# Gate stage of a two-layer network on eight cores: order of the copies, scans and small products

## The chip, the cores and the metric

The kernel runs on the 8 cores of one Trainium2 chip, every core with the same program on other data, and nothing is exchanged between them. The metric is the device time in microseconds of the slowest core. TensorE (PE in the profile) multiplies, VectorE (DVE), ScalarE (ACT) and GpSimd (POOL) work elementwise, SyncE (SP) issues the DMAs.

## The reference

Two parts, one after the other, for four sequences of 1024 tokens. The first is a memory layer; only its start matters here:

```python
k = _causal_dwconv(hidden @ Wk.T, ckw, ckb)      # v, q the same way
alpha = (jax.nn.sigmoid(hidden @ aW.T + ab) * 0.1).mean(-1)
eta = (jax.nn.sigmoid(hidden @ eW.T + eb) * 0.9 + 0.05).mean(-1)
theta = (jax.nn.softplus(hidden @ tW.T + tb) * LR).mean(-1)
def step(carry, xs):
    Sm = et[:, None] * Sm - tt[:, None] * gt
    Wm = (1.0 - at[:, None]) * Wm + Sm
...
out = out * jax.lax.rsqrt(jnp.mean(out * out, -1, keepdims=True) + EPS) * norm_g
gate = hidden @ gW.T + gb
return out * gate
```

Gradients `gt` are taken chunk by chunk (64 tokens) at the chunk's first state. The second part, six layers of local attention and feed-forward, takes over 80% of the time.

## The kernel before

Each core works on half a sequence (640 tokens that it stores, 384 before them that only feed the state, set to zero for a first half by the factor `live`). Four functions run one after the other, each a block of five instruction queues, with a barrier of all engines between: `load_and_norm` (0 to 12 us), `gates` (12.3 to 36.8), `chunks` (to 124) and `stream` (to the end). Inside a block the order on each engine is the order in the source, and semaphores tie the engines together.

`gates` prepares everything the chunk stage reads:

- Two projections (L329 gates, L331 keys, values and queries) for 1024 tokens in two halves. ScalarE takes the sigmoid of alpha and eta (L361), copies the others into `cin` (L364), and builds softplus of theta as max(x, 0) + log(1 + exp(-abs x)): abs (L366), x (L367), a function table load (L368), exp (L370), log (L372); VectorE adds (L434), and clears the dead tokens by `live` (L437).
- The causal convolution on VectorE: four taps (L418, L421 twice, L426), the last one first for keys and values (`turned`), later for queries.
- Means over the 32 rows of alpha and eta by products with 1/32 (L336) into the PSUM regions R2 and R4; ScalarE copies them out as `keep` and `eta` (L375, L377).
- Two scans along the tokens on VectorE (L449 `momentum_mix`, L451 `mix`), each chunk restarted through small copies and memsets (L442 to L446). The second needs the first and `keep`.
- Keys and values turned to one token per partition on TensorE (L353) by a unit matrix `turn`, which had a 65th column of 1/32 that gave the mean rate of the token too; ScalarE copies the halves out (L384) and scales the rate (L386).
- The output gate: weights `gwT` and bias `gbb` times `norm_g` on VectorE (L413), product (L343), addition (L431). GpSimd clears `keys_t` (L316, L317), in two halves of partitions, and at the end multiplies rate and mix (L322, L323). The last on ScalarE are four copies out of `mix` (L392 to L395) and the load of the sigmoid's table (L397).

Line numbers are those of the kernel before where nothing else is said.

Of the kernel before, what the change touches and what calls it, by code (L numbers as in the profile page):

```python
# [71 lines left out]
def network(nc, a, out):  # L72

    z = Shapes(a["Wqkv"], a["Wo"], a["q_scale"], a["W2"], a["mW1T"])
    with ExitStack() as ctx:
# [34 lines left out]
        with ExitStack() as memory:  # L110
            def msb(name, shape, dt=F32):
                return memory.enter_context(nc.sbuf_tensor(name, shape, dt))
            m = dict(
                hT=msb("hT", [P, SEQ]),

                turned=msb("turned", [3 * z.D, SEQ]),
                values=msb("values", [z.D, SEQ]), queries=msb("queries", [z.D, SEQ]),
                queries_a=msb("queries_a", [z.D, STREAM]), queries_b=msb("queries_b", [z.D, STREAM]),
                decay=msb("decay", [z.D, STREAM]), from_momentum=msb("from_momentum", [z.D, STREAM]),
                ends=msb("ends", [z.D, 3, z.NC]),  # L120

                by_token=msb("by_token", [CHUNK, z.NC, 2 * z.D + 1]),
                mix=msb("mix", [P, SEQ]), momentum_mix=msb("momentum_mix", [P, SEQ]),
                rate=msb("rate", [CHUNK, z.NC]), keys_norm=msb("keys_norm", [CHUNK, z.NC]), last_mix=msb("last_mix", [CHUNK, z.NC, 2]),
                state=msb("state", [z.D, 2, 3, 2, z.D]),
                proj=msb("proj", [P, 2, 3 * z.D]), conv=msb("conv", [3 * z.D, 5]), gate_bias=msb("gate_bias", [3 * z.D, 1]), live=msb("live", [P, 1]),
                gwT=msb("gwT", [P, z.DIM]), ng=msb("ng", [P, z.DIM]), gbb=msb("gbb", [P, z.DIM]),
            )
# [121 lines left out]
def gates(nc, z, a, t, m, loads):  # L250
# [8 lines left out]
    PAD = 3  # L259
    PER_TOKEN = 2 * D + 1  # L260
    with ExitStack() as ctx:
        def sb(name, shape, dt=F32):
            return ctx.enter_context(nc.sbuf_tensor(name, shape, dt))

        meanw = sb("meanw", [3 * D, P])

        turn = sb("turn", [3 * D, PER_TOKEN])
        cin = sb("cin", [3 * D, PAD + SEQ])
# [9 lines left out]
        keys_sq = sb("keys_sq", [CHUNK, NC, D])  # L278
        s = semaphores(nc, "g_", "consts pad turn_cleared turn_ready proj_made kvq_made kvq_evicted sigmoid_made abs_made exp_made log_made soft_made "
                       "gates_ready rates_ready mean_made mean_evicted conv_step conv_done by_token_made by_token_in_sbuf rate_ready keys_squared "  # L280
                       "identities_set starts_kept starts_cleared momentum_mixed mixed copied out_weights_ready out_gate_made keys_cleared constants")
# [3 lines left out]
        KEEP, ETA = R2, R4  # L285
        OUT_GATE = lambda g: R0[:, g * DIM:(g + 1) * DIM]
        starts = lambda x: x.rearrange("p (c t) -> p c t", t=CHUNK)[:, :, 0:1]
# [12 lines left out]
        def _(pool):  # L300
# [3 lines left out]
            pool.memset(cin[:, 0:PAD], 0.0).then_inc(s["pad"], 1)  # L304
            pool.memset(turn[:, :], 0.0).then_inc(s["turn_cleared"], 1)
            pool.wait_ge(s["turn_cleared"], 1)
            pool.tensor_copy(turn[0:2 * D, 0:2 * D], ident[0:2 * D, 0:2 * D]).then_inc(s["turn_ready"], 1)

# [11 lines left out]
            pool.wait_ge(s["rate_ready"], 1)  # L320
            pool.wait_ge(s["mixed"], 1)
# [4 lines left out]
        def _(pe):  # L326
# [19 lines left out]
            pe.wait_ge(s["kvq_evicted"], H2)  # L346
            pe.wait_ge(s["turn_ready"], 2)
            pe.wait_ge(s["conv_done"], 1)
            pe.wait_ge(s["rates_ready"], 1)
            for h in range(2):  # L350
                for i in range(4):
                    o = (4 * h + i) * P
                    mm = pe.matmul(BY_TOKEN[h][:, i, :], turned[:, o:o + P], turn[:, :], start=True, stop=True)  # L353
                mm.then_inc(s["by_token_made"], 1)

        @block.scalar
        def _(act):
# [14 lines left out]
            act.activation(soft_exp[SOFT, :], soft_exp[SOFT, :], ACT.Ln, bias=1.0).then_inc(s["log_made"], 1)  # L372
            act.wait_ge(s["consts"], 3)
            act.wait_ge(s["mean_made"], 1)
            act.activation(keep[:, :], KEEP[:, :], ACT.Identity, bias=offset[:, 0:1], scale=-0.1).then_inc(s["mean_evicted"], 1)  # L375
            act.wait_ge(s["mean_made"], 2)
            act.activation(eta[:, :], ETA[:, :], ACT.Identity, bias=offset[:, 1:2], scale=0.9).then_inc(s["mean_evicted"], 1)  # L377
            act.wait_ge(s["conv_done"], 1)
# [6 lines left out]
            act.wait_ge(s["by_token_in_sbuf"], 4)  # L385
            act.activation(m["rate"][:, :], by_token[:, :, 2 * D], ACT.Copy, scale=-0.1).then_inc(s["rate_ready"], 1)  # L386
            act.activation(keys_sq[:, :, :], by_token[:, :, 0:D], ACT.Square).then_inc(s["keys_squared"], 1)
# [6 lines left out]
            act.activation(m["ends"][:, 0, :], ends(m["mix"][INJ_A, :]), ACT.Copy)  # L394
            act.activation(m["ends"][:, 1, :], ends(m["mix"][INJ_E, :]), ACT.Copy)  # L395

            act.preload_act_table_set(SIGMOID)  # L397

        @block.vector
        def _(dve):  # L400
            dve.wait_ge(loads["gates"], 16 * 4)
            dve.tensor_scalar(conv[V_, :], conv[V_, :], 0.2, None, ALU.mult).then_inc(s["conv_step"], 1)
            dve.wait_ge(s["turn_cleared"], 1)
            dve.memset(turn[SOFT, 2 * D:PER_TOKEN], 1.0 / D).then_inc(s["turn_ready"], 1)
            dve.memset(fresh[INJ_E, :], 0.0).then_inc(s["identities_set"], 1)
# [3 lines left out]
            dve.tensor_scalar(gate[RATES, 0:FIRST], gate[RATES, 0:FIRST], live[RATES, 0:1], None, ALU.mult).then_inc(s["gates_ready"], 1)  # L409

            dve.wait_ge(loads["out_weights"], 16 * 4)
            for x in (m["gwT"], m["gbb"]):
                dve.tensor_tensor(x[:, :], x[:, :], m["ng"][:, :], ALU.mult).then_inc(s["out_weights_ready"], 1)  # L413

# [10 lines left out]
            def convolved(rows, dst):  # L425
# [3 lines left out]
            convolved(slice(0, 2 * D), turned[0:2 * D, :])  # L429
            dve.wait_ge(s["out_gate_made"], 1)  # L430
            dve.tensor_tensor(t["gate"][:, :, :], R0[:, 0:NT * DIM].rearrange("p (g n) -> p g n", n=DIM),  # L431
                              m["gbb"][:, :].unsqueeze(1).to_broadcast([P, NT, DIM]), ALU.add)
            dve.wait_ge(s["log_made"], 1)
            dve.scalar_tensor_tensor(out=turned[SOFT, :], in0=gate[SOFT, :], scalar=0.0, in1=soft_exp[SOFT, :],  # L434
                                     op0=ALU.max, op1=ALU.add).then_inc(s["soft_made"], 1)
            dve.wait_ge(s["soft_made"], 1)
            dve.tensor_scalar(turned[SOFT, 0:FIRST], turned[SOFT, 0:FIRST], live[SOFT, 0:1], None, ALU.mult).then_inc(s["rates_ready"], 1)  # L437
            convolved(Q_, m["queries"][:, :])

            dve.wait_ge(s["identities_set"], 3)  # L440
# [7 lines left out]
            rows = slice(0, CHUNK + D)  # L448
            dve.tensor_tensor_scan(m["momentum_mix"][rows, :], eta[rows, :], fresh[rows, :], 0.0, ALU.mult, ALU.add).then_inc(s["momentum_mixed"], 1)  # L449
            dve.wait_ge(s["momentum_mixed"], 1)  # L450
            dve.tensor_tensor_scan(m["mix"][:, :], keep[:, :], m["momentum_mix"][:, :], 0.0, ALU.mult, ALU.add).then_inc(s["mixed"], 1)  # L451
            dve.wait_ge(s["keys_squared"], 1)
            dve.tensor_reduce(m["keys_norm"][:, :], keys_sq[:, :, :], AX.X, ALU.add)
# [1589 lines left out]
```

## Time and profile before

| | us |
|---|---|
| median of 3 runs | 667.28 (666.72 to 686.11) |
| the profiled execution, whole | 665.66 |
| its span, slowest core (core 1) | 663.9 |
| spans of the eight cores | 661.1 to 663.9 |
| busy in the span: PE, DVE, ACT, POOL | 600.4, 535.0, 545.3, 516.3 |
| stage `gates`, first instructions to first of `chunks` | 12.30 to 36.83 |

The page covers one execution on the slowest core; times within it count from the span's start. In a timeline row stand start, duration, engine, line, operation, output and inputs, size, count, and in brackets how long the engine was idle before and what released it. "window_values" in such a row is the scratch memory in which `cacc`, `gate`, `keep`, `eta` and `fresh` lie; "R" is R0, R2 or R4, "b" the banks b6 and b7.

### The profile page before, as it was taken

What the parts mean: (1) busy time and instruction counts of PE and PEld (TensorE: products, weight loads), DVE (VectorE), ACT (ScalarE), POOL (GpSimd) and SP (SyncE); (2) the same over time, 40 slices, a digit from 0 to 9 for tenths busy, and PEclk for the clock granted to TensorE, in tenths of its full rate; (3) what the DMA queues carried; (4) which work ended last, traced back from release to release, by engine and by line L of the source; (5) the groups of instructions that cost most, each with busy time, mean ns of one, the idle gap of its engine ahead of it and who ended that gap; (6) DMA issues with size and microseconds to landing.
All of it is one profiled execution on the core that took longest, in us unless ns stands there. A gap on an engine that the chain in (4) does not pass through costs nothing.

```text
span 663.9 us, 18749 instructions; the slowest of 8 cores (661.1 to 663.9 us)
## 1 busy us (share of the span) xinstructions
PE 600.4 (90%) x7075; PEld 517.0 (78%) x7075; DVE 535.0 (81%) x1037; ACT 545.3 (82%) x922; POOL 516.3 (78%) x412
## 2 busy tenths in 40 slices
PE   3546899787799999999999999999999999999996
PEld 1334566585688888888888888888888888888885
DVE  5947668593878888888888888888888888888774
ACT  3877778524679999999999999999999999989876
POOL 2134666263599999999999999999999999999920
PEclk9755555656999999999999999999999999999999
DMA  2481242103233333335323353233433342222220
GB/s 54 74 178 35 66 121 67 43 1 80 57 82 84 101 82 81 80 83 142 89 72 82 80 141 97 71 91 94 127 81 82 82 108 66 65 65 66 66 65 21
DMA packets 45242, 53.43 MB, mean 80 GB/s; under 512 B 14528, under 2 KB 24544, under 8 KB 45024
## 3 DMA queue, kind: packets, MB, share of 16 engines
q1 hardware_dynamic: 45152, 52.23, 31.2%
q8 instruction: 57, 0.93, 0.6%
q14 instruction: 33, 0.27, 0.1%
HBM read 18.31 MB, written 0.33 MB: 28 GB/s over the span
## 4 chain that ended last, share of the span: by engine, by line
PE 71%; ACT 4%; DVE 3%; issue 2%; POOL 0%; DVEq 0%; ACTq 0%; POOLq 0%
PE R L1031 15%; PE R L1093 8%; PE R L1108 7%; PE b L1189 7%; PE R L1024 5%; PE R L1025 4%; PE R L1026 4%; PE b L1215 3%; PE b L1205 3%; PE b L1223 3%; PE R L1061 2%; PE R L1053 2%; PE R L1054 2%; PE b L1043 1%; PE b L1195 1%
## 5 line engine op out<-in xcount | busy, mean ns | idle before, releaser
L1881 POOL TENSOR_TENSOR rotated_k<-normed_k,scaled_tables 128x1024 f32<-128x1024 f32 x30 | 71.2, 2374 | 20.7 <-PE R L1031 11.6
L1885 POOL TENSOR_TENSOR normed_k<-normed_k,scaled_tables 128x1024 f32<-128x1024 f32 x30 | 73.4, 2448 | 0.1
L1889 POOL TENSOR_TENSOR rotated_k<-rotated_k,normed_k 128x1024 f32<-128x1024 f32 x30 | 71.8, 2392 | 0.2
L1355 ACT ACTIVATE keys_t<-R 64x1024 f32<-64x1024 f32 x58 | 59.1, 1019 | 13.0 <-PE R L1031 12.6
L1889 POOL TENSOR_TENSOR rotated_q<-rotated_q,normed_q 128x1024 f32<-128x1024 f32 x28 | 66.7, 2381 | 2.2
L1885 POOL TENSOR_TENSOR normed_q<-normed_q,scaled_tables 128x1024 f32<-128x1024 f32 x28 | 66.9, 2388 | 0.0
L1881 POOL TENSOR_TENSOR rotated_q<-normed_q,scaled_tables 128x1024 f32<-128x1024 f32 x28 | 66.2, 2366 | 0.5 <-DVE normed_q L1586 0.5
L1688 DVE TENSOR_TENSOR attn_out<-R,inv_prob_sum 128x1024 f32<-128x1024 f32 x29 | 35.5, 1225 | 37.6 <-PE R L1108 37.6
L1093 PE MATMUL R<-keys_t,queries_t 128*32 128x128 f32 x1856 | 58.5, 279 | 2.5 <-ACT queries_t L1347 2.0
L1189 PEld LDWEIGHTS b<-attn_out_t,wo 128*128 128x128 f32 x464 | 56.1, 191 | 2.6 <-issue 0.2
L1024 PE MATMUL R<-wqkv_high,x_high 128*128 128x512 f32 x120 | 54.7, 456 | 2.7 <-POOL x_low L1865 2.7
L1108 PE MATMUL R<-window_values,probs_t 128*32 128x128 f32 x1856 | 56.7, 274 | 0.0
L1189 PE MATMUL b<-attn_out_t,wo 128*128 128x128 f32 x464 | 56.5, 275 | 0.0
L1093 PEld LDWEIGHTS R<-keys_t,queries_t 128*32 128x32 f32 x1856 | 50.6, 112 | 6.7 <-ACT queries_t L1347 2.9
L1108 PEld LDWEIGHTS R<-window_values,probs_t 128*32 128x32 f32 x1856 | 48.9, 110 | 4.9 <-issue 4.7
L1025 PE MATMUL R<-wqkv_low,x_high 128*128 128x512 f32 x120 | 48.9, 407 | 0.0
L1026 PE MATMUL R<-wqkv_high,x_low 128*128 128x512 f32 x120 | 48.7, 405 | 0.0
L1624 DVE TENSOR_TENSOR R<-R,mask 128x1024 f32<-128x1024 f32 x29 | 35.7, 1231 | 7.1 <-PE R L1093 7.1
L1562 DVE TENSOR_REDUCE q_sums<-squares 128x16 f32<-128x1024 f32 x30 | 36.6, 1220 | 4.3 <-ACT squares L1337 3.5
L1865 POOL TENSOR_TENSOR x_low<-XS,x_high 128x128 fp32r<-128x128 f32 x30 | 23.1, 771 | 20.0 <-ACT x_high L1322 19.9
L1608 DVE TENSOR_TENSOR normed_k<-R,k_rnorm 128x1024 f32<-128x1024 f32 x30 | 36.5, 1217 | 2.5 <-ACT k_rnorm L1424 2.5
L1562 DVE TENSOR_REDUCE k_sums<-k_squares 128x16 f32<-128x1024 f32 x30 | 36.6, 1219 | 1.6 <-ACT k_squares L1342 0.8
(333 smaller groups left out, 1791.8 us busy)
## 6 DMA issues: line engine op xcount, KB each, us to landing
window_values<-values_raw SPq DMA_DIRECT2D x480, 64.0 KB, 2.0
wqkv<-in_Wqkv SPq DMA_DIRECT2D x36, 256.0 KB, 3.0
wo<-in_Wo SPq DMA_DIRECT2D x6, 512.0 KB, 4.7
w<-in_W SPq DMA_DIRECT2D x1, 2304.0 KB, 12.0
window_values<-keys_t SPq DMA_DIRECT2D x4, 512.0 KB, 8.9
w<-in_W SPq DMA_DIRECT2D x6, 192.0 KB, 4.7
X<-in_hidden SPq DMA_DIRECT2D x2, 256.0 KB, 3.4
tab<-in_rotary SPq DMA_DIRECT2D x1, 320.0 KB, 4.5
```

The costliest lines, as they stand in the source:

```text
L1024: pe.matmul(region[:, cols], x_high[:, slot, :], wqkv_high[:, i % THIRDS, cols], start=True, stop=False)
L1025: pe.matmul(region[:, cols], x_high[:, slot, :], wqkv_low[:, i % THIRDS, cols], start=False, stop=False)
L1026: mm = pe.matmul(region[:, cols], x_low[:, slot, :], wqkv_high[:, i % THIRDS, cols], start=False, stop=True)
L1031: mm = pe.transpose(region[:, p * P:(p + 1) * P], src[:, p * P:(p + 1) * P], ident[:, :])
L1093: mm = pe.matmul(SCORES[w, p * P:(p + 1) * P], queries_t[:, p, w], keys_t[:, p, :, o:o + K2], start=True, stop=True)
L1108: mm = pe.matmul(ATTENDED[w, p * P:(p + 1) * P], probs_t[:, p, w], window_values[:, i % 2, b, :, p * DH:(p + 1) * DH], start=True, stop=True)
L1189: mm = pe.matmul(PROJECTED, wo[:, layer(i) % 2, p * DIM:(p + 1) * DIM], attn_out_t[:, p, :], start=(p == 0), stop=(p == PAIRS - 1))
L1355: ins = act.activation(keys_t[rows, :, head, o:o + P], by_pair(KEYS_TURNED[rows, :]), ACT.Copy)
L1562: dve.tensor_reduce(sums[:, :, 0], heads(squares[:, :]), AX.X, ALU.add).then_inc(s[x + "_summed"], 1)
L1881: pool.tensor_tensor(Q4(rotated[:, :]), swapped(normed[:, :]), table(i % 2, c + 1), ALU.mult).then_inc(s[x + "_sin"], 1)
L1885: pool.tensor_tensor(Q4(normed[:, :]), Q4(normed[:, :]), table(i % 2, c), ALU.mult).then_inc(s[x + "_cos"], 1)
L1889: pool.tensor_tensor(rotated[:, :], rotated[:, :], normed[:, :], ALU.add).then_inc(s[x + "_rotated"], 1)
```

## The change

- ScalarE copies `keep` and `eta` out right behind abs, ahead of x, exp and log.
- VectorE makes the first scan, then softplus, then the second scan; the queries' convolution and the gate's addition come behind the second scan. The masking of the rates by `live` is gone: a column `rate_mean` of live/32 or 1/32 does it in the product.
- The rate's mean is taken by eight products of one column of their own (after softplus, into R4), copied by ScalarE in two pieces behind the copies out of `mix`. `turn` is 64x64, and the by-token products don't wait for the rates.
- GpSimd multiplies `gwT` and `gbb` by `norm_g` between its two halves of clearing `keys_t`, and waits for the loads there. The output gate's products go to R2 and wait for `keep` to be out of it.

```diff
-        turn = sb("turn", [3 * D, PER_TOKEN])
+        turn = sb("turn", [2 * D, PER_TOKEN])
+        rate_mean = sb("rate_mean", [3 * D, 2])
...
                 if i:
+                    pool.wait_ge(loads["out_weights"], 16 * 4)
+                    for x in (m["gwT"], m["gbb"]):
+                        pool.tensor_tensor(x[:, :], x[:, :], m["ng"][:, :], ALU.mult).then_inc(s["out_weights_ready"], 1)
+                    pool.wait_ge(s["out_weights_ready"], 2)
                     pool.wait_ge(s["keys_cleared"], 2 * i)
...
-            pe.wait_ge(s["sigmoid_made"], 1)
-            pe.wait_ge(s["abs_made"], 1)
+            pe.wait_ge(s["mean_evicted"], 1)
             pe.wait_ge(s["out_weights_ready"], 2)
...
             pe.wait_ge(s["conv_done"], 1)
-            pe.wait_ge(s["rates_ready"], 1)
...
+            pe.wait_ge(s["mean_evicted"], 2)
+            pe.wait_ge(s["rates_ready"], 1)
+            for i in range(NC // 2):
+                of = 0 if (i + 1) * P <= FIRST else 1
+                mm = pe.matmul(RATES_BY_TOKEN[:, i:i + 1], turned[SOFT, i * P:(i + 1) * P], rate_mean[SOFT, of:of + 1], start=True, stop=True)
+            mm.then_inc(s["rates_by_token"], 1)
...
             act.activation(soft_abs[SOFT, :], GATES[SOFT, :], ACT.Abs, bias=gate_bias[SOFT, 0:1])
+            act.wait_ge(s["consts"], 3)
+            act.wait_ge(s["mean_made"], 1)
+            act.activation(keep[:, :], KEEP[:, :], ACT.Identity, bias=offset[:, 0:1], scale=-0.1).then_inc(s["mean_evicted"], 1)
+            act.wait_ge(s["mean_made"], 2)
+            act.activation(eta[:, :], ETA[:, :], ACT.Identity, bias=offset[:, 1:2], scale=0.9).then_inc(s["mean_evicted"], 1)
...
+            act.wait_ge(s["rates_by_token"], 1)
+            for odd in range(2):
+                act.activation(rates[:, :, odd], RATES_BY_TOKEN[odd * CHUNK:(odd + 1) * CHUNK, :], ACT.Copy, scale=-0.1).then_inc(s["rate_ready"], 1)
```

On VectorE, from the stage's masking of the sigmoids on, before:

```order
L409 TENSOR_SCALAR window_values<-window_values,live 64x384
L413 TENSOR_TENSOR gwT<-gwT,ng 128x128
L413 TENSOR_TENSOR gbb<-gbb,ng 128x128
L418 TENSOR_SCALAR window_values<-cin,conv 96x1024
L421 SCALAR_TENSOR_TENSOR window_values<-cin,conv,window_values 96x1024 x2
L426 SCALAR_TENSOR_TENSOR turned<-cin,conv,window_values 64x1024
L431 TENSOR_TENSOR wo<-R,gbb 128x640
L434 SCALAR_TENSOR_TENSOR turned<-window_values 32x1024
L437 TENSOR_SCALAR turned<-turned,live 32x384
L426 SCALAR_TENSOR_TENSOR queries<-cin,conv,window_values 32x1024
L442 COPY window_values<-window_values 32x16
```

The same engine in the changed kernel, with its own line numbers (L420, L425, L433, L448 are L409, L418, L426, L434 of before; L446 and L451 are the scans):

```order
L420 TENSOR_SCALAR window_values<-window_values,live 64x384
L425 TENSOR_SCALAR window_values<-cin,conv 96x1024
L428 SCALAR_TENSOR_TENSOR window_values<-cin,conv,window_values 96x1024 x2
L433 SCALAR_TENSOR_TENSOR turned<-cin,conv,window_values 64x1024
L439 COPY window_values<-window_values 32x16
...
L446 SCALAR_TENSOR_TENSOR momentum_mix<-window_values 96x1024
L448 SCALAR_TENSOR_TENSOR turned<-window_values 32x1024
L451 SCALAR_TENSOR_TENSOR mix<-window_values,momentum_mix 128x1024
L433 SCALAR_TENSOR_TENSOR queries<-cin,conv,window_values 32x1024
L455 TENSOR_TENSOR wo<-R,gbb 128x640
```

The weights' multiplications are gone from ahead of the convolution; of the four that stood between it and the scans, one stands between the scans, two behind them, and one is gone.

On GpSimd, from the clearing of `keys_t` to its last product, before:

```order
L316 MEMSET keys_t 64x8x288
L317 MEMSET keys_t 64x8x32
L316 MEMSET keys_t 64x8x288
L317 MEMSET keys_t 64x8x32
L322 ISA
L322 TENSOR_TENSOR last_mix<-rate,mix 64x16
```

And in the changed kernel:

```order
L320 MEMSET keys_t 64x8x288
L321 MEMSET keys_t 64x8x32
L317 ISA
L317 TENSOR_TENSOR gwT<-gwT,ng 128x128
L317 TENSOR_TENSOR gbb<-gbb,ng 128x128
L320 MEMSET keys_t 64x8x288
L321 MEMSET keys_t 64x8x32
L326 TENSOR_TENSOR last_mix<-rate,mix 64x16
```

The instruction "ISA" stands ahead of GpSimd's first TENSOR_TENSOR in both, which is now that of the weights.

## Rows read from the trace of the kernel before

**Rows 1.** The page: its first line and the clock row.

```profile
span 663.9 us, 18749 instructions; the slowest of 8 cores (661.1 to 663.9 us)
...
PEclk9755555656999999999999999999999999999999
```

**Rows 2.** Waits of SyncE, 12 to 37.5 us: in total, times, longest.

```profile
SPq L261 <- PEq L261: 4.6, 1, 4.6
```

**Rows 3.** Timeline of ScalarE, 18 to 36 us: start, duration, then the instruction.

```profile
19.86 1.09 ACT L367 ACTIVATE window_values<-R,gate_bias 32x1024 f32<-32x1024 f32 x1
...
24.43 1.12 ACT L375 ACTIVATE window_values<-R,offset 128x1024 f32<-128x1024 f32 x1
25.44 1.11 ACT L377 ACTIVATE window_values<-R,offset 128x1024 f32<-128x1024 f32 x1
...
29.96 0.79 ACT L384 ACTIVATE by_token<-b 64x260 f32<-64x260 f32 x2 [0.91 <-PE b L353]
...
31.57 0.23 ACT L390 ACTIVATE ends<-momentum_mix 32x16 f32<-32x16 f32 x1
32.71 0.73 ACT L392 ACTIVATE decay<-mix 32x640 f32<-32x640 f32 x1 [0.92 <-DVE mix L451]
...
34.70 1.28 ACT L397 ACT_TABLE_LOAD   x1
```

**Rows 4.** Timeline of VectorE, 17 to 34 us.

```profile
17.29 1.17 DVE L409 TENSOR_SCALAR window_values<-window_values,live 64x384 f32<-64x384 f32 x1 [2.22 <-ACT window_values L361]
...
18.97 0.81 DVE L418 TENSOR_SCALAR window_values<-cin,conv 96x1024 f32<-96x1024 f32 x1
...
22.44 1.27 DVE L426 SCALAR_TENSOR_TENSOR turned<-cin,conv,window_values 64x1024 f32<-64x1024 f32 x1
23.64 0.81 DVE L431 TENSOR_TENSOR wo<-R,gbb 128x640 f32<-128x640 f32 x1
24.46 1.22 DVE L434 SCALAR_TENSOR_TENSOR turned<-window_values 32x1024 f32<-32x1024 f32 x1
25.72 0.41 DVE L437 TENSOR_SCALAR turned<-turned,live 32x384 f32<-32x384 f32 x1
...
27.46 0.17 DVE L442 COPY window_values<-window_values 32x16 f32<-32x16 f32 x1
...
28.06 2.29 DVE L449 TENSOR_TENSOR_SCAN momentum_mix<-window_values 96x1024 f32<-96x1024 f32 x1
30.39 2.29 DVE L451 TENSOR_TENSOR_SCAN mix<-window_values,momentum_mix 128x1024 f32<-128x1024 f32 x1
32.59 0.65 DVE L453 TENSOR_REDUCE keys_norm<-keys_sq 64x16 f32<-64x512 f32 x1
```

**Rows 5.** Timeline of TensorE, 17 to 34 us.

```profile
18.60 1.99 PE L336 MATMUL R<-window_values,meanw 32*128 32x512 f32 x8 [0.41 <-DVE window_values L409]
21.05 1.35 PE L343 MATMUL R<-gwT,hT 128*128 128x128 f32 x10 [0.46 <-issue]
26.27 3.65 PE L353 MATMUL b<-turn,turned 96*128 96x65 f32 x16 [3.87 <-DVE turned L437]
```

**Rows 6.** Timeline of GpSimd, 16 to 34 us.

```profile
16.23 2.01 POOL L316 MEMSET keys_t<- 64x2304 f32 x1
...
32.85 0.22 POOL L322 TENSOR_TENSOR last_mix<-rate,mix 64x16 f32<-64x16 f32 x1 [14.15 <-DVE mix L451]
```

**Rows 7.** Tile gbb: its load's issue, landing on core 1, landing on core 5.

```profile
L217 SPq DMA_DIRECT2D gbb<-in_gb x1: 430/430/430, 13.6 to 13.6; - x1
...
DMA to landing us min/median/max: 4.1/4.1/4.1
...
DMA to landing us min/median/max: 2.9/2.9/2.9
```

**Rows 8.** Lines L322 and L1865: durations (min/median/max, ns), first and last start.

```profile
L322 POOLq MODIFY_POOL_CONFIG  x2: 3/3/3, 18.7 to 18.7; - x2
...
L1865 POOL TENSOR_TENSOR x_low<-XS,x_high x30: 452/929/940, 125.9 to 606.4; 128x128 fp32r<-128x128 f32 x30
```

More of the change, by code:

```diff
@@ L120, in network @@
                 ends=msb("ends", [z.D, 3, z.NC]),
-                by_token=msb("by_token", [CHUNK, z.NC, 2 * z.D + 1]),
+                by_token=msb("by_token", [CHUNK, z.NC, 2 * z.D]),
                 mix=msb("mix", [P, SEQ]), momentum_mix=msb("momentum_mix", [P, SEQ]),
@@ L259, in gates @@
     PAD = 3
-    PER_TOKEN = 2 * D + 1
+    PER_TOKEN = 2 * D
     with ExitStack() as ctx:
@@ L285, in gates @@
         KEEP, ETA = R2, R4
-        OUT_GATE = lambda g: R0[:, g * DIM:(g + 1) * DIM]
+        RATES_BY_TOKEN = R4[:, 0:NC // 2]
+        OUT_GATE = lambda g: R2[:, g * DIM:(g + 1) * DIM]
         starts = lambda x: x.rearrange("p (c t) -> p c t", t=CHUNK)[:, :, 0:1]
@@ L304, in _ @@
             pool.memset(cin[:, 0:PAD], 0.0).then_inc(s["pad"], 1)
-            pool.memset(turn[:, :], 0.0).then_inc(s["turn_cleared"], 1)
-            pool.wait_ge(s["turn_cleared"], 1)
-            pool.tensor_copy(turn[0:2 * D, 0:2 * D], ident[0:2 * D, 0:2 * D]).then_inc(s["turn_ready"], 1)
+            pool.tensor_copy(turn[:, :], ident[0:2 * D, 0:2 * D]).then_inc(s["turn_ready"], 1)
             pool.tensor_copy(fresh[0:CHUNK, :].rearrange("p (c t) -> p c t", t=CHUNK),
@@ L319, in _ @@
             pool.wait_ge(s["keys_cleared"], 4)
-            pool.wait_ge(s["rate_ready"], 1)
+            pool.wait_ge(s["rate_ready"], 2)
             pool.wait_ge(s["mixed"], 1)
@@ L346, in _ @@
             pe.wait_ge(s["kvq_evicted"], H2)
-            pe.wait_ge(s["turn_ready"], 2)
+            pe.wait_ge(s["turn_ready"], 3)
             pe.wait_ge(s["conv_done"], 1)
-            pe.wait_ge(s["rates_ready"], 1)
             for h in range(2):
@@ L352, in _ @@
                     o = (4 * h + i) * P
-                    mm = pe.matmul(BY_TOKEN[h][:, i, :], turned[:, o:o + P], turn[:, :], start=True, stop=True)
+                    mm = pe.matmul(BY_TOKEN[h][:, i, :], turned[0:2 * D, o:o + P], turn[:, :], start=True, stop=True)
                 mm.then_inc(s["by_token_made"], 1)
+            pe.wait_ge(s["mean_evicted"], 2)
[4 more added lines that the diff above has]
+            mm.then_inc(s["rates_by_token"], 1)
         @block.scalar
@@ L385, in _ @@
             act.wait_ge(s["by_token_in_sbuf"], 4)
-            act.activation(m["rate"][:, :], by_token[:, :, 2 * D], ACT.Copy, scale=-0.1).then_inc(s["rate_ready"], 1)
             act.activation(keys_sq[:, :, :], by_token[:, :, 0:D], ACT.Square).then_inc(s["keys_squared"], 1)
@@ L395, in _ @@
             act.activation(m["ends"][:, 1, :], ends(m["mix"][INJ_E, :]), ACT.Copy)
+            rates = m["rate"][:, :].rearrange("p (i two) -> p i two", two=2)
+            act.wait_ge(s["rates_by_token"], 1)
+            for odd in range(2):
+                act.activation(rates[:, :, odd], RATES_BY_TOKEN[odd * CHUNK:(odd + 1) * CHUNK, :], ACT.Copy, scale=-0.1).then_inc(s["rate_ready"], 1)
             act.preload_act_table_set(SIGMOID)
@@ L402, in _ @@
             dve.tensor_scalar(conv[V_, :], conv[V_, :], 0.2, None, ALU.mult).then_inc(s["conv_step"], 1)
-            dve.wait_ge(s["turn_cleared"], 1)
-            dve.memset(turn[SOFT, 2 * D:PER_TOKEN], 1.0 / D).then_inc(s["turn_ready"], 1)
+            dve.memset(rate_mean[SOFT, 1:2], 1.0 / D).then_inc(s["turn_ready"], 1)
+            dve.tensor_scalar(rate_mean[SOFT, 0:1], live[SOFT, 0:1], 1.0 / D, None, ALU.mult).then_inc(s["turn_ready"], 1)
             dve.memset(fresh[INJ_E, :], 0.0).then_inc(s["identities_set"], 1)
@@ L409, in _ @@
             dve.tensor_scalar(gate[RATES, 0:FIRST], gate[RATES, 0:FIRST], live[RATES, 0:1], None, ALU.mult).then_inc(s["gates_ready"], 1)
-            dve.wait_ge(loads["out_weights"], 16 * 4)
-            for x in (m["gwT"], m["gbb"]):
-                dve.tensor_tensor(x[:, :], x[:, :], m["ng"][:, :], ALU.mult).then_inc(s["out_weights_ready"], 1)
             dve.wait_ge(s["conv_step"], 1)
@@ L429, in _ @@
             convolved(slice(0, 2 * D), turned[0:2 * D, :])
[L430 to L438, printed above, removed]
             dve.wait_ge(s["identities_set"], 3)
@@ L449, in _ @@
             dve.tensor_tensor_scan(m["momentum_mix"][rows, :], eta[rows, :], fresh[rows, :], 0.0, ALU.mult, ALU.add).then_inc(s["momentum_mixed"], 1)
+            dve.wait_ge(s["log_made"], 1)
+            dve.scalar_tensor_tensor(out=turned[SOFT, :], in0=gate[SOFT, :], scalar=0.0, in1=soft_exp[SOFT, :],
+                                     op0=ALU.max, op1=ALU.add).then_inc(s["rates_ready"], 1)
             dve.wait_ge(s["momentum_mixed"], 1)
             dve.tensor_tensor_scan(m["mix"][:, :], keep[:, :], m["momentum_mix"][:, :], 0.0, ALU.mult, ALU.add).then_inc(s["mixed"], 1)
+            convolved(Q_, m["queries"][:, :])
+            dve.wait_ge(s["out_weights_ready"], 2)
+            dve.wait_ge(s["out_gate_made"], 1)
+            dve.tensor_tensor(t["gate"][:, :, :], R2[:, 0:NT * DIM].rearrange("p (g n) -> p g n", n=DIM),
+                              m["gbb"][:, :].unsqueeze(1).to_broadcast([P, NT, DIM]), ALU.add)
             dve.wait_ge(s["keys_squared"], 1)
```

9 lines of the change are left out of this document (2 added, 7 removed).

## The prediction

> **What bounds the kernel now.** I read the page first, then who waits for whom, then the timeline of each engine from 12 to 37 us: the stage "gates", in which every edit lies. The span is 663.9 us on core 1, the slowest, and 661.1 on the fastest [rows 1]. The stage begins at 12.3 us with all engines behind one barrier and ends at another. SyncE has issued everything 4.6 us before it and sits idle [rows 2]. ScalarE is last: it begins its load of a function table at 34.70 for 1.28 [rows 3], so it ends at 35.98. VectorE's last reduction ends at 33.24 [rows 4]; GpSimd's small products, begun at 32.85, end soon after 33 [rows 6]. ScalarE's last run begins at 32.71 (L392), after 0.92 us idle, released by the scan of L451 on VectorE. From there to the end of the table load are 3.27 us (35.98 - 32.71).
>
> VectorE sets that release. From 18.97 (L418) to the end of the second scan at 32.68 (30.39 + 2.29) its instructions follow each other almost without a gap [rows 4]. So the stage is VectorE's queue and then 3.27 us of ScalarE.
>
> **The change, part by part.**
>
> *VectorE's order.* Between the convolution of keys and values (L426, ends 22.44 + 1.27 = 23.71) and the small copies ahead of the first scan (L442, 27.46) stand the gate's addition, the softplus, the masking of the rates and the convolution of the queries: 3.75 us. Of them only the softplus is still ahead of the second scan. It costs its step to the next instruction, 1.26 (25.72 - 24.46). So 2.5 us are saved if nothing else is late. The first scan starts 0.60 after the small copies (28.06 - 27.46), the second 2.33 after the first (30.39 - 28.06) [rows 4].
>
> *Are the means there?* ScalarE now copies them from 19.86, where L367 starts today [rows 3]. The eight passes of the mean products run from 18.60 to 20.59 [rows 5]: the first mean is ready about 19.8, the second before the second copy. The step from copy to copy is 1.01 (25.44 - 24.43), so the copies end by 22.0, before 23.71. Hidden.
>
> *Is the logarithm there?* Today 3.48 us pass from L367's end (19.86 + 1.09 = 20.95) over table, exponential and logarithm to L375's start at 24.43 [rows 3]. The same instruction now starts after two copies, at 21.88, and ends at 22.97; the logarithm ends at 26.45. Undisturbed, the small copies start at 23.74, the first scan at 24.34 and ends at 26.63: the logarithm is 0.2 us early. Softplus from 26.67, second scan from 27.93, release at 30.22, which is 2.46 sooner than 32.68.
>
> *ScalarE's queue.* It must be ready by then. The products by token (3.65 us, L353 [rows 5]) no longer wait for L437 but for the convolution, from 23.85 to 27.5. ScalarE copies the values (1.12 at most, as L375) and the first half (0.79) from 26.45 on and is at 28.3 when the second half has long come. From the second half's copy to the end of L390 it takes 1.84 today (31.57 + 0.23 - 29.96) [rows 3]: ready at 30.2, just in time. Behind the release its run is 3.27 plus two copies of the rate, 0.23 long as L390, 0.48 with gaps: 3.75. Undisturbed end: 30.25 + 3.75 = 34.0, against 35.98: **-2.0 us**.
>
> *The rate's own products.* Sixteen passes of one column, bounded by nothing and by the 3.65 us of L353's sixteen [rows 5]; I take the upper end. After the softplus they run from 28.0 to 31.6 and the rate copies start at 32.2 (30.25 and about 2.0 for the four copies from L392 to L397). Hidden, with 0.6 us of cover; if that is gone ScalarE waits the difference.
>
> *VectorE behind the second scan.* Convolution of the queries 1.27, addition 0.81, reduction 0.65 [rows 4]: 2.73 after 30.22, over at 33.0, a microsecond before ScalarE. Hidden. *SyncE* issues until about 31.4, 4.6 before the barrier. Hidden while the stage ends later.
>
> *GpSimd.* The edits at the stage's start (a memset less there, two tiny writes on VectorE) lie under the 2.22 us that VectorE idles ahead of L409 [rows 4]. What matters are the two multiplications by norm_g. They come between the two halves of the clearing of keys_t, and GpSimd waits for their loads. Today the second half starts at 16.23 [rows 6]. The last load is issued at 13.6 and lands 4.1 us later, at 17.7, on core 1, and after 2.9 us on core 5 [rows 7]. A 128x128 multiplication on GpSimd takes 0.45 to 0.94 us (L1865 [rows 8]); below that only the 0.22 of a 64x16 one stands [rows 6]. I take 0.45, because VectorE presses little here. So the 2.01 us of clearing start at about 18.7 on core 1, and at 17.3 to 17.5 on core 5.
>
> Here lies the cost. L409, 64x384, takes 1.17 us; L437, the same operation on as many elements a partition, takes 0.41 [rows 4]. L409 starts at 17.29, inside GpSimd's memset (16.23 to 18.24 [rows 6]), and ends 0.22 after it. I read this as VectorE standing still until the memset is done. L418 is an instruction of that kind and starts at 18.97. A clearing begun at 18.7 would hold it to 20.7, so that it ends about 21.3 instead of 19.78: 1.57 later. On core 5 it would be 0.3 to 0.6. If VectorE comes first, nothing. L409 itself is now free, worth 0.76, but ScalarE's slot at 19.86 comes after it and takes the gain: nothing.
>
> The Trainium skill, "SBUF — State Buffer", section "SBUF: two separate sides", calls this an exclusive lock: whichever of the two starts first keeps the shared ports for its whole instruction. The end of L409 agrees for the case that GpSimd is first; no row here shows the other case. By the rule the 0.27 us between 18.7 and 18.97 decide everything: behind them the result is -0.4, ahead of them -2.0.
>
> *Sum on core 1.* The convolution ends at 25.28, the small copies start at 25.31, the first scan at 25.91 and ends at 28.20; softplus from 28.24, second scan from 29.50, release at 31.79. ScalarE is ready before. End 31.82 + 3.75 = 35.57: **-0.4 us**. Cores whose loads land sooner or later gain 1 to 2, but the metric is the slowest core, and one of the slow ones with the full collision suffices. As landings vary I take -0.5.
>
> The chunk stage behind is a chain of short dependent steps and moves as a whole. Made on the profiled execution (665.66; span 663.9) the sum gives 665.2. The median shown is 667.28, the lowest run 666.72; on the level between these, 667.0, it is **666.5**.
>
> **Rivals.**
> 1. *No collision on the slow cores*: the clearing starts after L418's successor, because the multiplications are nearer to 0.94 or the load lands later. For it: the margin is 0.27 us. Against: an early landing as on core 5 leaves part of it. Time: -2.0, 665.0.
> 2. *Slower: the first multiplication on GpSimd starts late.* A configuration instruction stands ahead of GpSimd's first TENSOR_TENSOR, at 18.7 [rows 8], with 14.15 us idle behind it that would hide any cost [rows 6]. Now it stands right ahead of the weights' multiplication, for which TensorE waits with the out-gate products (1.35) and the by-token products (3.65) queued behind [rows 5]. Break-even: the release of 32.23 (35.98 - 3.75) less 1.84, 3.65, 1.35 and 0.2 of gaps is 25.2 for the end of the multiplications, 6.5 us later than I take. Beyond it each microsecond costs one. At the bound, 14 us after 16.2, they'd end at 31.2 and the stage at about 41.9: +5.9, 672.9. Against: nothing shows a cost at all; the product after the idle time started 0.17 after its release.
> 3. *A start late by less.* Then L418 is free, but the clearing may fall on the small copies at 23.74. If these are held as L409 was, up to 2.0 us, the result is again 0 to -0.5, 666.5 to 667; if not, 665.0. The Trainium skill, "GPSIMD Engine Reference", section "2.1 Instruction dispatch", states about 6 us for the first call of freshly loaded code; no row here shows one. By that figure, an estimate, the clearing would run from about 23.0 to 25.0: this rival, not the slower one.
> 4. *The clock swallows or doubles the gain.* The page's clock row goes 5, 6, 5, 6, 9 from 100 to 183 us, in slices of 16.6 [rows 1]: TensorE works there at its lower level with stretches at the higher. A start moved by 0.4 to 2 us may meet them otherwise. I bound it by the 2.8 us between the fastest and slowest core, either way.
>
> **How the numbers follow.** Collision on a slow core (666.5): 0.48. Rival 1: 0.26. Rival 3: 0.12. Rival 4 beyond what the others give: 0.09. Rival 2 beyond break-even: 0.05. The range reaches below rival 1 by a part of the clock's effect (663.9) and above no gain by 1.0, somewhat more than the two runs differ (668.0). A measurement of this kernel can tell about 2% (13 us) from no change; no case reaches it: within 2% 0.97.
>
> **What would show it.** In the profile after: GpSimd's multiplications near 17.8 and 18.2 and its memset at 18.7; L418's successor L425 at about 2.3 us instead of 0.81 on core 1; the end of the second scan near 31.8; the rate's products over before their copies; the table load last on ScalarE; the chunk stage's first instructions about 0.4 us sooner. Wrong if L425 still takes 0.81 on the slow cores (then -2.0), if VectorE idles ahead of L448 (logarithm late), or if TensorE waits for the weights past 24 us.

## The result and the profile after

| | before | changed |
|---|---|---|
| median of 8 runs, us | 667.05 (lowest 666.34) | 665.45 (lowest 664.57) |
| ratio, 95% interval | | 0.9972 (0.9962 to 0.9983) |
| span, slowest core | 663.9 (core 1) | 663.5 (core 4) |
| spans of the cores | 661.1 to 663.9 | 659.8 to 663.5 |

Two of the changed kernel's runs (684.89 and 709.32) and one of the kernel before were disturbed on four of the eight cores and are not in the ratio. The ratio is a gain of 1.9 us, 1.1 to 2.5. First the page of the changed kernel, to be read against [rows 1], then its spans and mean granted clocks by core:

```profile
span 663.5 us, 18783 instructions; the slowest of 8 cores (659.8 to 663.5 us)
...
PEclk9755555656899999999999999999999999999999
```

```profile
core 1: 660.3 us, clock 0.901
...
core 3: 663.3 us, clock 0.897
core 4: 663.5 us, clock 0.895
core 5: 659.8 us, clock 0.901
```

The slowest core is now another one. Core 1, on which the prediction was worked out, is in this execution among the fast. The timeline of VectorE on core 1, against [rows 4] (columns as there: start, duration, engine, line, operation; L420, L425, L433, L439, L448 are L409, L418, L426, L442, L434 of before):

```profile
17.28 0.41 DVE L420 TENSOR_SCALAR window_values<-window_values,live 64x384 f32<-64x384 f32 x1 [2.22 <-ACT window_values L369]
19.10 2.50 DVE L425 TENSOR_SCALAR window_values<-cin,conv 96x1024 f32<-96x1024 f32 x1 [1.40 <-ACT cin L372]
...
24.27 1.27 DVE L433 SCALAR_TENSOR_TENSOR turned<-cin,conv,window_values 64x1024 f32<-64x1024 f32 x1
25.57 0.17 DVE L439 COPY window_values<-window_values 32x16 f32<-32x16 f32 x1
...
26.18 2.29 DVE L446 TENSOR_TENSOR_SCAN momentum_mix<-window_values 96x1024 f32<-96x1024 f32 x1
28.49 1.22 DVE L448 SCALAR_TENSOR_TENSOR turned<-window_values 32x1024 f32<-32x1024 f32 x1
29.74 2.29 DVE L451 TENSOR_TENSOR_SCAN mix<-window_values,momentum_mix 128x1024 f32<-128x1024 f32 x1
```

The timeline of GpSimd on the same core, against [rows 6]:

```profile
18.12 0.45 POOL L317 TENSOR_TENSOR gwT<-gwT,ng 128x128 f32<-128x128 f32 x1 [2.16 <-DMA gbb<-in_gb]
18.53 0.45 POOL L317 TENSOR_TENSOR gbb<-gbb,ng 128x128 f32<-128x128 f32 x1
19.04 2.01 POOL L320 MEMSET keys_t<- 64x2304 f32 x1
...
36.60 0.17 POOL L583 MEMSET state<- 32x96 f32 x1 [1.63 <-POOLq L69]
```

The masking, free of the clearing, takes 0.41 instead of 1.17. The first convolution step takes 2.50 instead of 0.81: GpSimd's clearing began 0.06 us before it, ended at 21.05, and the step ended 0.55 behind that. Both came later than the prediction had them (18.7 and 18.97): the load landed later, and the step, no longer behind the multiplications, now waits for ScalarE's copy into `cin`. The second scan ends at 32.03 (31.79 in the prediction) and the chunk stage begins at 36.60, 0.23 sooner than at 36.83. The timelines of ScalarE, against [rows 3], and TensorE, against [rows 5], on core 1 of the changed kernel:

```profile
20.34 1.11 ACT L377 ACTIVATE window_values<-R,offset 128x1024 f32<-128x1024 f32 x1 [0.25 <-PE R L340]
...
32.07 0.73 ACT L399 ACTIVATE decay<-mix 32x640 f32<-32x640 f32 x1 [1.00 <-DVE mix L451]
...
34.06 0.37 ACT L406 ACTIVATE rate<-R 64x8 f32<-64x8 f32 x2
34.45 1.28 ACT L408 ACT_TABLE_LOAD   x1
```

```profile
18.26 1.99 PE L340 MATMUL R<-window_values,meanw 32*128 32x512 f32 x8
...
29.86 3.54 PE L361 MATMUL R<-rate_mean,turned 32*128 32x1 f32 x16 [0.52 <-DVE turned L448]
```

ScalarE still ends last (35.73) and still waits for the second scan. The rate's products end at 33.40, 0.66 before their copies.

Core 7 shows the same stage where the step came first, at 18.32, before the clearing could. Its VectorE timeline and, below, its GpSimd timeline in the changed kernel:

```profile
18.32 0.81 DVE L425 TENSOR_SCALAR window_values<-cin,conv 96x1024 f32<-96x1024 f32 x1 [0.83 <-ACT cin L372]
...
26.43 1.22 DVE L448 SCALAR_TENSOR_TENSOR turned<-window_values 32x1024 f32<-32x1024 f32 x1 [0.43 <-ACT window_values L385]
```

```profile
18.64 2.45 POOL L320 MEMSET keys_t<- 64x2304 f32 x1
```

Now it is GpSimd that stands still: the step ends at 19.13 (18.32 + 0.81), 0.49 us into the clearing, which takes 0.44 longer than its 2.01. On this core the stage is 22.35 us long, against 24.33 before: -2.0, as much as the undisturbed sum of the prediction, though partly from other causes (see point 1 below).

The stages of one profiled execution of each kernel, each length the mean of the eight cores. "Gates" runs from GpSimd's first instruction of that stage to its first of the chunk stage (12.30 and 36.60 on core 1 of the changed kernel), "chunks" to its first of the stream stage, "stream" is the rest of the span.

| kernel | gates | of the cores | chunks | stream |
|---|---|---|---|---|
| before | 24.75 | 24.33 to 25.23 | 88.13 | 537.4 |
| changed | 23.74 | 22.35 to 24.30 | 87.85 | 537.8 |
| e1_clear_later | 22.83 | 22.35 to 23.32 | 87.83 | 540.1 |
| e2_weights_on_vector | 23.14 | 22.97 to 23.87 | 87.84 | 539.1 |
| e3_weights_on_gpsimd | 25.68 | 24.50 to 26.52 | 88.03 | 538.8 |
| e4_two_more | 23.45 | 22.03 to 24.42 | 87.80 | 542.7 |
| e5_changed_again | 23.11 | 22.10 to 23.74 | 87.80 | 537.9 |
| e6_clear_later_again | 22.90 | 22.33 to 23.50 | 87.80 | 538.3 |
| e7_table_early | 23.38 | 22.79 to 24.07 | 87.78 | 537.8 |
| e8_values_on_gpsimd | 22.40 | 21.90 to 23.04 | 88.17 | 539.2 |
| e9_clear_later_third | 22.60 | 22.02 to 23.51 | 87.85 | 540.1 |

### The profile page after: what moved, and what is told of

It is laid out like the page before. It is cut to its first block, busy times and chain, and to the rows that moved or that the text cites. A ratio compares the mean times of both kernels' runs of the same rounds, so it can differ in the third digit from the quotient of the medians.

```text
span 663.5 us, 18783 instructions; the slowest of 8 cores (659.8 to 663.5 us)
## 1 busy us (share of the span) xinstructions
PE 604.1 (91%) x7091; PEld 520.7 (78%) x7091; DVE 535.2 (81%) x1035; ACT 545.4 (82%) x923; POOL 517.3 (78%) x413
## 4 chain that ended last, share of the span: by engine, by line
PE 73%; DVE 3%; ACT 3%; issue 2%; POOL 0%; DVEq 0%; ACTq 0%; POOLq 0%
PE R L1036 16%; PE R L1098 8%; PE R L1113 8%; PE b L1194 7%; PE R L1029 5%; PE R L1030 4%; PE R L1031 4%; PE b L1220 3%; PE b L1210 3%; PE b L1228 3%; PE R L1066 3%; PE R L1058 2%; PE R L1059 2%; PE b L1048 1%; PE b L1200 1%
```

## The experiments

**e1_clear_later: the clearing behind the convolution's first step.**

```diff
                     pool.wait_ge(s["keys_cleared"], 2 * i)
+                    pool.wait_ge(s["conv_step"], 2)
                 pool.memset(keys_t[rows, :, other, :], 0.0).then_inc(s["keys_cleared"], 1)
```

> The changed kernel, but GpSimd waits for the convolution's first step (conv_step 2) ahead of its second clearing of keys_t. Theory (the clearing holds the first step of the convolution): that step (L425) takes 0.81 us on every core instead of 2.15 to 2.63, the second scan ends 1.2 to 1.8 us sooner on seven of the eight cores, the stage from 12.3 us to the chunk stage is 22.3 to 23.0 us long as on core 7 of the changed kernel (mean of the cores there 23.75), and the time is about 1.0 us below the changed kernel's, some 3 below the one before. Rival (the step is slow for another reason, such as the loads or the new place of the multiplications): the step stays above 1.4 us and the time that of the changed kernel.

The step took 0.81 or 0.82 us on all eight cores and the gates stage 22.83: against the 23.74 of the changed kernel, the clearing's start alone costs 0.9 us on the mean of that execution. The time does not show it (ratio 1.0002, 0.9972 to 1.0032): on this chip the undisturbed runs of the kernel before, too, scatter from 666.0 to 673.7. Cores 0 and 1 add something. Their weights landed only at 19.3 and 19.9, so that the clearing fell on the small copies. VectorE's timeline on core 1 of e1, then GpSimd's:

```profile
22.32 1.35 DVE L434 SCALAR_TENSOR_TENSOR turned<-cin,conv,window_values 64x1024 f32<-64x1024 f32 x1
23.70 1.00 DVE L440 COPY window_values<-window_values 32x16 f32<-32x16 f32 x1
```

```profile
19.95 1.26 POOL L317 TENSOR_TENSOR gwT<-gwT,ng 128x128 f32<-128x128 f32 x1 [3.98 <-DMA gbb<-in_gb]
21.17 1.43 POOL L317 TENSOR_TENSOR gbb<-gbb,ng 128x128 f32<-128x128 f32 x1
22.66 2.01 POOL L321 MEMSET keys_t<- 64x2304 f32 x1
```

A copy of 16 columns takes 1.00 instead of 0.17 and ends 0.03 us behind the clearing, and so it does on core 0: rival 3 of the prediction, seen on two cores of this kernel. GpSimd's multiplications, beside VectorE's two-input steps, take 1.26 and 1.43 instead of 0.45, while the clearing beside such a step (L434) keeps its 2.01. The Trainium skill, "SBUF — State Buffer", section "SBUF: two separate sides", says just that: a VectorE operation with two SBUF inputs shuts out only GpSimd operations that read.

**e2_weights_on_vector: the new order without GpSimd's part.**

```diff
                 if i:
-                    pool.wait_ge(loads["out_weights"], 16 * 4)
-                    for x in (m["gwT"], m["gbb"]):
-                        pool.tensor_tensor(x[:, :], x[:, :], m["ng"][:, :], ALU.mult).then_inc(s["out_weights_ready"], 1)
-                    pool.wait_ge(s["out_weights_ready"], 2)
                     pool.wait_ge(s["keys_cleared"], 2 * i)
...
             dve.tensor_scalar(gate[RATES, 0:FIRST], gate[RATES, 0:FIRST], live[RATES, 0:1], None, ALU.mult).then_inc(s["gates_ready"], 1)
+            dve.wait_ge(loads["out_weights"], 16 * 4)
+            for x in (m["gwT"], m["gbb"]):
+                dve.tensor_tensor(x[:, :], x[:, :], m["ng"][:, :], ALU.mult).then_inc(s["out_weights_ready"], 1)
```

> The changed kernel with the two multiplications by norm_g back on VectorE behind the masking of the sigmoids, so that GpSimd clears both halves in one go as before: the new order alone. Theory: masking takes 1.17 again and hides nothing new, the first convolution step 0.81, stage 22.4 to 23.2 us, time about 1.0 us below the changed kernel. Rival (the order itself was worth only the 1 us that the cores gained on the mean, and the clearing is beside the point): stage near 23.75 us, the time that of the changed kernel.

As the theory had it for the stage: the step 0.80 or 0.81 everywhere, gates 23.14, although the masking is held again (0.96). The order of the copies, scans and late additions is worth 1.6 us of the stage alone; moving the weights to GpSimd where the change put them took 0.6 of it back in the execution above, and nothing in that of e5 below (23.11). Ratio 0.9969 (0.9935 to 1.0003): the time does not settle it.

**e3_weights_on_gpsimd: GpSimd's part without the new order.** The diff is e2's the other way round, on the kernel before; the gate's addition waits for the weights as well.

> The kernel before with one edit: the multiplications by norm_g on GpSimd between its two clearings, all else in the old order. Theory: the first convolution step takes 2.2 to 2.6 us, everything behind it on VectorE is later by 1.2 to 1.8, and the stage is that much longer (25.9 to 26.5 us, before 24.7 on the mean); the time is 1 to 1.7 us above the one before. Rival (clearing without effect): the stage keeps its 24.7 us and the time that of before.

The row of VectorE's timeline on core 2 of e3:

```profile
19.19 2.32 DVE L419 TENSOR_SCALAR window_values<-cin,conv 96x1024 f32<-96x1024 f32 x1 [1.74 <-ACT cin L368]
```

Four cores were held (1.71 to 2.32) and four took 0.81. The stage is 25.68, 0.9 longer than before, short of the 1.2 expected at least, since I had assumed all cores to be hit. Which core is hit is decided by when the loads land: the four that were held had their second multiplication at 18.32 to 18.44, the others at 18.83 or later. Ratio 0.9996 (0.9961 to 1.0030): not resolved.

**e4_two_more: two instructions more on VectorE.**

```diff
+            dve.memset(spare[:, 0:1], 0.0)
+            dve.memset(spare[:, 1:2], 0.0)
             dve.memset(m["momentum_mix"][INJ_A, :], 0.0).then_inc(s["identities_set"], 1)
```

> The changed kernel with two memsets of one column more on VectorE, where it idles at the start of the stage. VectorE had two instructions more before the change. Theory (the 0.4 us stall in VectorE's queue in the first chunk, which before stood ahead of the sum of the gradient's parts and since the change stands one instruction later, moves with the count of instructions): it stands again ahead of that sum, and the chunk stage is 88.1 us long as before instead of 87.8. Rival (the by-token rows of 64 instead of 65 columns, or the time at which the stage starts, shortened it): 87.8 stays. The gate stage is that of the changed kernel.

This one asks for the 0.28 us that the chunk stage gained, in which no line was edited. In the kernel before, VectorE stops there without a reason in the semaphores, once on the path (chunk 0, ahead of the sum of the gradient's parts); in the changed kernel later, behind that sum, where ScalarE no longer waits for it. VectorE's timeline in chunk 0 of core 1, the kernel before and then the changed one (in brackets the idle time ahead):

```profile
40.43 0.15 DVE L815 SCALAR_TENSOR_TENSOR c_grad_sq<-c_dz_part,c_error_part 64x1 f32<-64x1 f32 x1 [0.50 <-DVE c_dz_scratch L810]
```

```profile
40.26 0.22 DVE L823 TENSOR_TENSOR c_dz_mix<-c_dz,last_mix 64x64 f32<-64x64 f32 x1 [0.30 <-issue]
```

Chunk 0, from its first VectorE instruction to that of chunk 1, is 5.17 us long before and 5.00 after on core 1, chunk 5 is 5.04 and 4.93, the other early ones 4.73 in both. With the two memsets (one execution) the stall did not return to chunk 0 (4.80 us); it stands ahead of the same sum in chunk 5 (5.10), and the chunk stage stays at 87.80. The kernel of e2, which also has two VectorE instructions more than the changed one, shows the same: 4.79 and 5.13. So the stall does move with VectorE's program, but not back to where it was: the prediction of 88.1 missed. In e3, with the old time of start and the old by-token rows of 65 but two VectorE instructions fewer, chunk 0 is 4.99 us, as in the changed kernel. That speaks for the program's place and against the start time and the row width. (The stage of e3 is 88.03 all the same, because its chunk 2 takes 4.89 to 4.96 instead of 4.73.) What VectorE waits for there stays open.

**e5_changed_again, e6_clear_later_again: the two beside each other on a quieter chip.** No edit to the changed kernel, and the edit of e1.

> The changed kernel itself once more, beside the next two on one chip. Theory (the time is the slowest of eight sums: a gate stage that differs by core with the loads' landing, and a stream stage of 535.8 to 540 us that goes by the granted clock of the core, not by its gate stage): over the eight cores the stream stage is longer where the mean clock is lower and shows no tie to the gate stage; gates about 23.7 us on the mean, 1.0 below before, chunk stage 87.8; the whole 1 to 2 us below before. Rival (the slowest core is the one with the latest gate stage): the longest span belongs to the core with the longest gate stage.

> The changed kernel with GpSimd's second clearing behind the convolution's first step, as in e1_clear_later, beside the changed kernel on one chip. Theory: gates 22.8 us on the mean, first step 0.81 us everywhere, time 0.9 us below the changed kernel's where clocks are equal. Rival (a gain in the gate stage is lost in the stream stage by the clock): same time as the changed kernel although the stage is shorter.

e5: ratio 0.9984 (0.9975 to 0.9993), e6: 0.9963 (0.9949 to 0.9976); medians 665.64 and 664.08, before 666.62. The waiting clearing is better by 1.6 us in the medians, where 0.9 was expected. e6 has its gates at 22.90, on every core 0.81 for the step. In the profiled execution of e5 the loads landed so that six cores had the step at 0.85 to 1.13 and only two at 2.2 to 2.5, and the gates stage is 23.11, not the 23.7 expected: the collision is a matter of the execution. This execution took 663.89 us, the fastest of the eleven (the next took 664.83), and e6's 663.84. So the traces show only 0.2 us of the 1.6; that the rest is collisions in the other runs fits, but is not shown.

The rival on the slowest core was not right: the core with the longest gates stage (core 6, 23.74) has the shortest span, 659.1, and the longest span (core 2, 662.1) goes with 22.81. But the theory missed as well in that it saw no tie. In e6 the four cores with 22.3 to 22.8 us of gates take 539.3 to 539.4 in the stream stage, at a granted clock of 0.70 or 0.71 from 124 to 185 us; the four with 22.9 to 23.5 take 537.2 to 537.3, at 0.75 or 0.76. In the kernel before it is the same (under 24.7: 537.5 to 539.0; above: 535.8 to 536.9), in e7 it is not: there the three cores with 22.8 have the shortest stream stages, 536.0 to 536.1. So it stays open whether a core that starts the stream stage sooner loses a part of that by the clock, as the rival in e6's expectation says. No run here moves the start of the stream stage alone.

**e7_table_early: the table load ahead of the wait for the second scan.**

```diff
             act.activation(m["ends"][:, 2, :], ends(m["momentum_mix"][INJ_E, :]), ACT.Copy)
+            act.preload_act_table_set(SIGMOID)
...
-            act.preload_act_table_set(SIGMOID)
```

> As e6_clear_later_again, and ScalarE loads the sigmoid's table ahead of its wait for the second scan, where it idles, instead of at the stage's end. Theory (behind the second scan ScalarE's last run sets the stage's end): that run is 1.28 us shorter, VectorE's last three (2.7 us behind the scan) become the end, and the stage is 0.9 to 1.2 us shorter, 21.7 to 21.9 on the mean. Rival (the barrier waits for another engine, or the load delays the copies where ScalarE does not idle): 0 to 0.3 us.

Wrong, and the rival's side of it: 23.38, half a microsecond longer than e6. The idle time that I wanted to use (1.00 us ahead of L399 in the changed kernel) was made by the collision. Without it ScalarE arrives as the scan ends. ScalarE's timeline on core 1 of e7, then GpSimd's:

```profile
30.23 1.28 ACT L399 ACT_TABLE_LOAD   x1
31.52 0.73 ACT L401 ACTIVATE decay<-mix 32x640 f32<-32x640 f32 x1
```

```profile
34.02 0.22 POOL L327 TENSOR_TENSOR last_mix<-rate,mix 64x16 f32<-64x16 f32 x1 [12.11 <-ACT rate L408]
```

The load moved from behind the run to in front of it, and GpSimd's last products, which follow the rate's copies, became the end. Ratio 0.9982 (0.9965 to 1.0).

**e8_values_on_gpsimd, e9_clear_later_third: room for the load, and the kernel of e6 beside it.**

```diff
-            act.activation(m["values"][:, :], turned[V_, :], ACT.Copy)
...
+            pool.wait_ge(s["conv_done"], 2)
+            pool.tensor_copy(m["values"][:, :], turned[V_, :]).then_inc(s["values_copied"], 1)
+            pool.wait_ge(s["values_copied"], 1)
             pool.wait_ge(s["keys_cleared"], 4)
```

> As e7_table_early, and GpSimd copies the values (1.05 us on ScalarE until now), behind the queries' convolution. In e7_table_early the table load found no idle time: without the collision ScalarE is ready only when the second scan ends. Theory: with the copy gone ScalarE has 1.05 us, the load ends within 0.3 us of the second scan, the rate's copies end 1.1 us sooner than the load did in e6_clear_later_again, and the stage is bounded by VectorE's last reduction and GpSimd's last products, about 0.6 us shorter than in e6_clear_later_again: 22.2 to 22.5 on the mean. Rival (GpSimd's copy and VectorE's instructions hold each other up, or GpSimd's last products are late): 22.9 or more.

> The kernel of e6_clear_later_again once more, beside e8_values_on_gpsimd: gates 22.8 to 22.9 us on the mean, first step 0.81 us on every core, time 2 to 2.5 us below the one before. Rival: no difference to the one before on a chip whose clocks differ, as in e1_clear_later.

The gates stage is 22.40, within the theory's 22.2 to 22.5; beside e9 (22.60) that is 0.2 less, beside e1 and e6 0.4 to 0.5. But the chunk stage is 88.17 instead of 87.85 and takes it back. The 0.3 us lie in chunk 2, 5.05 us long instead of 4.73 on all eight cores, and there in front of one GpSimd product. GpSimd's timeline on core 1 of e8, then of e9:

```profile
45.81 0.24 POOL L601 TENSOR_TENSOR c_hidden_sigmoid<-c_hidden,c_sigmoid 64x32 f32<-64x32 f32 x1 [0.95 <-DVE c_hidden L779]
```

```profile
46.18 0.24 POOL L600 TENSOR_TENSOR c_hidden_sigmoid<-c_hidden,c_sigmoid 64x32 f32<-64x32 f32 x1 [0.63 <-DVE c_hidden L778]
```

VectorE's program is the same in both; GpSimd has one instruction more in e8. Ratio 0.9966 (0.9953 to 0.9979), e9 0.9960 (0.9946 to 0.9974). Nothing was measured faster than the changed kernel with one wait more: 0.9963 and 0.9960 on two chips, and not resolved on the first. But the wait does not free the step everywhere. In e9 it took 0.91 to 1.08 us on four cores, where 0.81 was expected: there GpSimd's multiplications themselves lay beside it. VectorE's timeline on core 1 of e9, then GpSimd's:

```profile
18.76 1.08 DVE L426 TENSOR_SCALAR window_values<-cin,conv 96x1024 f32<-96x1024 f32 x1 [1.27 <-ACT cin L373]
```

```profile
18.84 0.45 POOL L317 TENSOR_TENSOR gbb<-gbb,ng 128x128 f32<-128x128 f32 x1
```

## Why the prediction was right, and where not

The time, 665.45, lies in the range and the direction is right. The likeliest case gave -0.5 us and the measurement is -1.9 (1.1 to 2.5), nearer to rival 1's -2.0; but rival 1's reason, no collision on the slow cores, is not what happened. So it is the width of the range that holds the result, not its centre.

1. *VectorE's order: right.* On core 7, undisturbed, the stage is 2.0 us shorter, and e2 gives 1.6 on the mean. That core 7 meets the forecast exactly is partly luck: the second scan ends 2.27 us sooner there (29.97 for 32.24), not 2.46. The first step began 0.22 sooner, since nothing of VectorE's stands ahead of it any more, and 0.43 was lost to the logarithm (5).
2. *The clearing holds the convolution's first step: right in kind and size.* 2.50 us on core 1 where 2.3 was forecast, 1.40 to 2.63 on seven cores of eight. e1 removes it by the clearing's start alone. That core 1 was hit hung on 0.06 us, where the prediction had a margin of 0.27, and in e5 six cores escape the clearing. On core 5 I had 0.3 to 0.6 us for it and it was 1.34, because the load landed later than in the trace before (3.8 us after its issue, not 2.9).
3. *"The metric is the slowest core, and one of the slow ones with the full collision suffices": this step failed.* It took the cores that ended late before (1, 3 and 5) for those that end late again. Cores 1 and 5 were hit (2.50 and 2.15 us for the step) and yet are among the three that end first, at 660.3 and 659.8. Core 1 has the longest gates stage, 24.30; core 4 has 23.48 and ends last, at 663.5. The gates stage differs by 2 us between the cores, the stream stage by 4 in the same execution (535.7 to 540.1). The trace before showed this already: core 1 was slowest with a gates stage of 24.52, below the mean, and a stream stage of 539.0, against 535.8 to 537.5 on the five cores that ended sooner. In the changed kernel the stream stage goes with the granted clock between its start and 185 us, as the view by stretch shows. Its columns: stretch, length, busy time of PE, PEld, DVE, ACT and POOL, granted clock, DMA share, GB/s. Core 4, then core 5:

```profile
124.00:185.00 61.00, 50.39 (x383) 42.81 (x383) 42.50 (x50) 25.88 (x46) 29.85 (x19) 0.69 0.22 56
```

```profile
124.00:185.00 61.00, 50.21 (x407) 42.11 (x408) 45.87 (x58) 28.36 (x51) 34.09 (x21) 0.76 0.22 56
```

At 0.69 of full clock the stream stage of core 4 takes 540.1 us, at 0.76 that of core 5 takes 535.9. This stretch is not the whole of it: in e4 all eight cores have 0.69 to 0.72 there, and four take 545.7 to 545.9 and four 539.5 to 540.1. Since the stream stage decides who is last, a core's gain counts with its chance of being last, and the mean over the cores is the better term: -1.0, not -0.4. That is argued, and holds only if the stream stage does not answer to its own start (e6). My rival 4 had the clock as a disturbance of the result's size; in these traces it goes with which core ends last.

4. *"The chunk stage moves as a whole": off by 0.28.* It is also shorter, by stalls that moved (e4). -1.0 and -0.28 make -1.3, within the interval; the remaining 0.6 can't be told from noise.
5. *"The first mean is ready about 19.8" and "the logarithm is 0.2 us early": wrong, without effect on core 1, where the collision hid it.* ScalarE's first copy starts at 20.34, released by TensorE only when all eight passes were over (20.25); all eight cores show the same 0.06 to 0.09 us. The logarithm is later by as much as that copy. On core 7, where nothing else is late, VectorE idles 0.43 us for it ahead of L448, a sign that the prediction had named as being wrong. In e6, with the collision gone, it idles 0.29 to 0.42 us there on all eight cores: the logarithm is what limits the second scan next.
6. *ScalarE's last run: 3.66 us (35.73 - 32.07), forecast 3.75. Rate products: hidden with 0.66, forecast 0.6.* Right.
7. *Rival 2, a late first multiplication on GpSimd: refuted.* It started at 18.12, released by the load. Nothing like the 6 us of "GPSIMD Engine Reference", section "2.1 Instruction dispatch", of the Trainium skill lies between the configuration instruction and it (15.91 to 18.12 on core 1, 15.71 to 17.06 on core 4); the wait of 2.16 us ended with the load.

## What to carry to other kernels

When an instruction is moved onto GpSimd, look at what it pushes back there, not only at the instruction: here a memset nobody waited for came to lie on a VectorE step that everybody waited for, and one wait on a step already counted by a semaphore put that right. In a program on many cores, ask which core ends last and why before you price a stage on the slowest core of one trace; if a later stage spreads the cores more than the edited one, the mean over the cores is the better estimate of the edit's gain. An idle gap seen beside a collision may be the collision's own, and gone once that is mended. And one trace of a race between two engines shows one outcome of it: the same kernel had the step at 1.40 us or more on seven cores in one and on two in the next.

## What the runs showed of the hardware

The holding goes both ways: VectorE's tensor_scalar and small copy from SBUF end 0.03 to 0.55 us behind a GpSimd memset that got in first (2.50 for 0.81, 1.00 for 0.17), and a memset that came second took 2.45 for 2.01. A GpSimd multiplication that got in first holds the step as well (1.08 for 0.81 in e9). VectorE's own memset of 32x1024 kept its 0.91 us beside GpSimd's clearing. A VectorE row's start does not say that it got in: on core 2 the step's row starts at 18.68, 0.07 before the clearing's, and still takes 2.63; GpSimd's multiplication ended in between, at 18.69.

On VectorE stalls of 0.2 to 0.4 us that no semaphore explains stand at fixed places of the program, the same on every core looked at, and move when two instructions are added or taken away about 30 instructions (chunk 0) or 125 (chunk 5) earlier. GpSimd has one of 0.3 us in chunk 2 of e8, on all eight cores, where its own program has one instruction more. In the chunk stage that is worth up to 0.3 us, as much as many an edit. The cause is open.

The eight passes of the mean products, on two sets of 32 rows of the array, do not run one behind the other as the prediction took them: in the changed kernel they start in pairs, 0.01 to 0.05 us apart (18.26 and 18.27, 18.79 and 18.80, and so on, on core 1). So there is no moment half-way at which one mean is ready. That the pairs are one pass of each mean fits this and ScalarE's start, but no row names it.
